# First loads ordered by need, first normalization in halves, late constants, last results stored tile by tile

## The diff under test

- The four DMAs of the key weights become two of 512 columns; all weight loads now wait for the second x tile.
- The load of x block 1 and of the value bias waits until both halves of the key weights have landed.
- The load of the core's own rows of group 0, the fp32 identity, the mask, the output scales and the four scale tables move from the start to block 1, output tile 21. Their waits are split and moved to the places of use.
- The first normalization runs on tiles 0 and 1, then on tiles 2 and 3. VectorE's memsets go ahead of it, and ScalarE does one square root on a dummy first.
- The last group's results are stored by SyncE's queue in eight DMAs of 256 KB, one per row tile and half, each as soon as VectorE has added it. The waits at the end are adapted.

```diff
     def sp(sync):
...
         sync.dma_start(out=bqk_c[:], in_=bqk_d).then_inc(s_bq, 16)
+        sync.wait_ge(s_wk[0], 16)
+        sync.wait_ge(s_wk[1], 16)
         sync.dma_start(out=xr[1][:], in_=x_blk(1)).then_inc(s_x, 16)
-        consts = [(bvb, bvb_d), (identf, identf_d), (maskt, mask_d), (s3b, s3b_d)]
-        for dst, src in consts + [(scc[nm], sc_d[nm]) for nm in scc]:
-            sync.dma_start(out=dst[:], in_=src).then_inc(s_const, 16)
-        sync.wait_ge(s_xt, xt_n(0, 3))
-        sync.dma_start(out=xr[0][:], in_=own(0)).then_inc(s_xl[0], 16)
+        sync.dma_start(out=bvb[:], in_=bvb_d).then_inc(s_bv, 16)
...
+                if a == 1 and r == 21:
+                    sync.wait_ge(s_xt, xt_n(0, 3))
+                    sync.dma_start(out=xr[0][:], in_=own(0)).then_inc(s_xl[0], 16)
+                    for dst, src in ((identf, identf_d), (maskt, mask_d)):
+                        sync.dma_start(out=dst[:], in_=src).then_inc(s_const, 16)
+                    for dst, src in [(s3b, s3b_d)] + [(scc[nm], sc_d[nm]) for nm in scc]:
+                        sync.dma_start(out=dst[:], in_=src).then_inc(s_fc, 16)
...
-        for i in range(2):
-            sync.wait_ge(s_out[i], 64)
+        b = NGRP - 1
+        for half in range(2):
+            for t in range(4):
+                sync.wait_ge(s_y, 8 * b + 4 * half + t + 1)
+                sync.dma_start(out=out_d[b * 512 + t * 128:b * 512 + (t + 1) * 128, half * 512:(half + 1) * 512],
+                               in_=xr[b % 2][:, t, half * 512:(half + 1) * 512]).then_inc(s_fin, 16)
+        sync.wait_ge(s_fin, 128)

     def pool(gp):
-        for s_, dst, src, parts in ((s_wk, wqk_bf[:, :, 1024:2048], wqk_d[:, 1024:2048], 4),
-                                    (s_wq, wqk_bf[:, :, 0:1024], wqk_d[:, 0:1024], 2),
-                                    (s_wv, wv_bf[:], wv_d, 2)):
+        gp.wait_ge(s_x0[1], 16)
+        for s_, dst, src in ((s_wk, wqk_bf[:, :, 1024:2048], wqk_d[:, 1024:2048]),
+                             (s_wq, wqk_bf[:, :, 0:1024], wqk_d[:, 0:1024]),
+                             (s_wv, wv_bf[:], wv_d)):
+            for h in range(2):
+                gp.dma_start(out=dst[:, :, h * 512:(h + 1) * 512],
+                             in_=src.rearrange("(i p) o -> p i o", p=128)[:, :, h * 512:(h + 1) * 512]).then_inc(s_[h], 16)
...
-        y_store(NGRP - 1)
-        for i in range(2):
-            gp.wait_ge(s_out[i], 64)
+        gp.wait_ge(s_out[0], 64)
+        gp.wait_ge(s_out[1], 32)

     def dve(vector):
...
-        for t in range(4):
-            vector.wait_ge(s_x0[t], 16)
-            ln_stat(0, xr[0], 2 * t)
-            ln_stat(0, xr[0], 2 * t + 1)
-        ln_var(0)
-        ln_nb(0)
+        vector.memset(rec4[1][:], 1.0).then_inc(s_warm, 1)
...
+        for h in range(2):
+            for t in (2 * h, 2 * h + 1):
+                vector.wait_ge(s_x0[t], 16)
+                ln_stat(0, xr[0], 2 * t)
+                ln_stat(0, xr[0], 2 * t + 1)
+            ln_var(0, 2 * h, 2 * h + 2)
+            ln_nb(0, h + 1, 2 * h, 2 * h + 2)
         for t in range(4):
             ln_copy(0, t, xn_fm[0], pt[t % 2])
-        vector.wait_ge(s_const, 16 * 8)

     def act(scalar):
...
-        ln_sqrt(0)
-        for t in range(4):
-            ln_tile(0, xr[0], xn_tm, t)
+        scalar.wait_ge(s_warm, 1)
+        scalar.activation(rstd4[1][:], rec4[1][:], AF.Sqrt)
+        for h in range(2):
+            ln_sqrt(0, h + 1, 2 * h, 2 * h + 2)
+            scalar.wait_ge(s_nb, h + 1)
+            ln_tile(0, xr[0], xn_tm, 2 * h)
+            ln_tile(0, xr[0], xn_tm, 2 * h + 1)
```

More of the change, by code:

```diff
@@ L134, in _build @@
     two = lambda name: [sem(f"{name}{i}") for i in range(2)]
-    s_id, s_bq, s_const, s_cast, s_ini = (sem(n) for n in ("s_id", "s_bq", "s_const", "s_cast", "s_ini"))
-    s_wk, s_wq, s_wv = [sem(f"s_wk{i}") for i in range(4)], two("s_wq"), two("s_wv")
+    s_id, s_bq, s_bv, s_const, s_fc = (sem(n) for n in ("s_id", "s_bq", "s_bv", "s_const", "s_fc"))
+    s_cast, s_ini, s_warm = sem("s_cast"), sem("s_ini"), sem("s_warm")
+    s_wk, s_wq, s_wv = two("s_wk"), two("s_wq"), two("s_wv")
     s_x0 = [sem(f"s_x0_{t}") for t in range(4)]
@@ L152, in _build @@
     s_mm3, s_yt, s_y = sem("s_mm3"), sem("s_yt"), sem("s_y")
-    s_out = two("s_out")
+    s_out, s_fin = two("s_out"), sem("s_fin")
     E_of = lambda g: 8 * g + 8
@@ L169, in _build @@
     xt_n = lambda i, t: 4 * i + t + 1
+    rs_n = lambda i: i + 2
     pmm_n = lambda a, r: NT * a + r + 1
@@ L257, in sp @@
                 sync.dma_start(out=wring[n % 3][:], in_=wall[u]).then_inc(s_w[n % 3], 16)
-        for i in range(2):
-            sync.wait_ge(s_out[i], 64)
-    def pool(gp):
-        for s_, dst, src, parts in ((s_wk, wqk_bf[:, :, 1024:2048], wqk_d[:, 1024:2048], 4),
-                                    (s_wq, wqk_bf[:, :, 0:1024], wqk_d[:, 0:1024], 2),
-                                    (s_wv, wv_bf[:], wv_d, 2)):
[L266 to L269, removed]
+        b = NGRP - 1
[5 more added lines that the diff above has]
+        sync.wait_ge(s_fin, 128)
+    def pool(gp):
+        gp.wait_ge(s_x0[1], 16)
[5 more added lines that the diff above has]
+                             in_=src.rearrange("(i p) o -> p i o", p=128)[:, :, h * 512:(h + 1) * 512]).then_inc(s_[h], 16)
         if not exact:
@@ L471, in pe @@
                 if r < 8:
-                    if a == 0 and r % 2 == 0:
-                        tensor.wait_ge(s_wk[r // 2], 16)
+                    if a == 0 and r % 4 == 0:
+                        tensor.wait_ge(s_wk[r // 4], 16)
                     for ic in range(8):
@@ L582, in ln_stat, with ln_var, ln_nb @@
             vector.bn_stats(stats[i % 2][:, k * 6:k * 6 + 6], xb[:, k // 2, k % 2 * 512:k % 2 * 512 + 512])
-        def ln_var(i):
+        def ln_var(i, t0=0, t1=4):
             p = i % 2
             vector.drain()
-            for t in range(4):
+            for t in range(t0, t1):
                 vector.bn_aggr(mv[p][:, 2 * t:2 * t + 2], stats[p][:, t * 12:t * 12 + 12])
             vector.drain()
-            vector.tensor_scalar_add(tmp4[p][:], mv[p][:].rearrange("p (t s) -> p t s", s=2)[:, :, 1], EPS)
+            vector.tensor_scalar_add(tmp4[p][:, t0:t1], mv[p][:].rearrange("p (t s) -> p t s", s=2)[:, t0:t1, 1], EPS)
             vector.drain()
-            vector.reciprocal(rec4[p][:], tmp4[p][:]).then_inc(s_rec, 1)
-        def ln_nb(i):
+            vector.reciprocal(rec4[p][:, t0:t1], tmp4[p][:, t0:t1]).then_inc(s_rec, 1)
+        def ln_nb(i, n, t0=0, t1=4):
             p = i % 2
-            vector.wait_ge(s_rstd, i + 1)
-            vector.scalar_tensor_tensor(nb4[p][:], mv[p][:].rearrange("p (t s) -> p t s", s=2)[:, :, 0], -1.0,
-                                        rstd4[p][:], ALU.mult, ALU.mult).then_inc(s_nb, 1)
+            vector.wait_ge(s_rstd, n)
+            vector.scalar_tensor_tensor(nb4[p][:, t0:t1], mv[p][:].rearrange("p (t s) -> p t s", s=2)[:, t0:t1, 0], -1.0,
+                                        rstd4[p][:, t0:t1], ALU.mult, ALU.mult).then_inc(s_nb, 1)
         def ln_copy(i, t, xn, bank):
@@ L742, in dve @@
                 if r == (8 if i < NBLK else 10):
-                    ln_nb(i)
+                    ln_nb(i, rs_n(i))
+                if r == 16 and a == 0:
+                    vector.wait_ge(s_bv, 16)
+                if r == 16 and a == 2:
+                    vector.wait_ge(s_const, 32)
                 if r >= 16:
@@ L764, in dve @@
                     next(more, None)
+        vector.wait_ge(s_fc, 16 * 5)
         vector.wait_ge(s_pmm, pmm_n(NBLK - 1, NT - 1))
@@ L785, in dve @@
                 ln_var(NBLK + b + 1)
-                ln_nb(NBLK + b + 1)
+                ln_nb(NBLK + b + 1, rs_n(NBLK + b + 1))
             y_out(b, 0)
@@ L794, in act, with ln_sqrt @@
     def act(scalar):
-        def ln_sqrt(i):
-            scalar.wait_ge(s_rec, i + 1)
-            scalar.activation(rstd4[i % 2][:], rec4[i % 2][:], AF.Sqrt).then_inc(s_rstd, 1)
+        def ln_sqrt(i, n, t0=0, t1=4):
+            scalar.wait_ge(s_rec, n)
+            scalar.activation(rstd4[i % 2][:, t0:t1], rec4[i % 2][:, t0:t1], AF.Sqrt).then_inc(s_rstd, 1)
         def ln_tile(i, xb, xnt, t):
-            if t == 0:
-                scalar.wait_ge(s_nb, i + 1)
+            if i > 0 and t == 0:
+                scalar.wait_ge(s_nb, rs_n(i))
             scalar.activation(xnt[:, t, :], xb[:, t, :], AF.Identity, scale=rstd4[i % 2][:, t:t + 1],
@@ L854, in act @@
                 if r == (7 if i < NBLK else 9):
-                    ln_sqrt(i)
+                    ln_sqrt(i, rs_n(i))
                 if r == 18 and a == 1:
@@ L861, in act @@
                     next(more, None)
+        scalar.wait_ge(s_fc, 16 * 5)
         for b in range(NGRP):
@@ L882, in act @@
             if b + 1 < NGRP:
-                ln_sqrt(NBLK + b + 1)
+                ln_sqrt(NBLK + b + 1, rs_n(NBLK + b + 1))
                 for t in range(4):
```

## The computation

```python
x = x + attn(_layernorm(x), Wqk, bqk, Wv, bv)       # 16 heads of 64, causal
x = x + ffn(_layernorm(x), w1, w2, h1, h2, w3)

def attn(x):
    query, key = split(x @ Wqk + bqk)               # Wqk 1024 x 2048
    value = x @ Wv + bv                             # Wv 1024 x 1024
    return softmax(causal(query @ key.T / 8)) @ value

def ffn(x):                                         # weights -1, 0 or 1, one scale per output
    h = silu((x @ w1.T) * w1_s) * ((x @ w2.T) * w2_s)       # 1024 -> 4096
    h = gelu((h @ h1.T) * h1_s)                             # 4096 -> 4096
    h = gelu((h @ h2.T) * h2_s)                             # 4096 -> 4096
    return (h @ w3.T) * w3_s                                # 4096 -> 1024
```

## Where the time went without the edit

| | before |
|---|---|
| timed runs, median (lowest to highest) | 3594.28 us (3260.72 to 3793.74) |
| profiled execution, its own time | 3212.89 us |
| span of the slowest core | 3211.1 us |
| spans of the 8 cores | 3206.3 to 3211.1 us |
| mean granted TensorE clock | 0.993 to 0.994 |
| TensorE matmul busy | 3111.5 us (97%) |
| VectorE, ScalarE, GpSimd busy | 35%, 49%, 6% |
| TensorE busy, 40:60 and 60:80 us | 13.24 and 13.29 us of 20 each |
| DMA share, 0:40, 40:60, 60:80, 80:100 us | 0.98, 1.15, 1.07, 0.29 |
| granted clock, the same stretches | 0.96, 0.74, 0.84, 0.99 |
| store of 1024 KB of results, issue to landing, median | 6.6 us |

### Its profile

One profiled execution on the slowest core, in us unless ns is written; L12 is line 12 of the kernel. 1 busy time (PEld: TensorE's weight loads), 2 busy tenths in 40 slices (PEclk: granted clock), 3 DMA queues, 4 the chain that ended last, 5 costly groups with the idle time before them and its releaser, 6 DMA issues.

```text
span 3210.6 us, 45119 instructions; the slowest of 8 cores (3206.3 to 3211.1 us)
## 1 busy us (share of the span) xinstructions
PE 3111.5 (97%) x16201; PEld 1388.6 (43%) x16514; DVE 1109.8 (35%) x1592; ACT 1572.9 (49%) x1739; POOL 177.5 (6%) x226
## 2 busy tenths in 40 slices
PE   4999999999999999999999999999999999999998
PEld 2544444444444444444444444444444444444443
DVE  2466721333333213444444313555555410000001
ACT  2355433665666136677777136777777522010110
POOL 2323210000000000000000000000000000000000
PEclk8999999999999999999999999999999999999999
DMA  9333264444444553444444653344443444444443
GB/s 204 133 112 99 80 193 168 145 145 151 152 145 150 192 187 130 149 158 142 147 138 145 210 184 131 135 143 164 149 145 108 143 163 151 157 147 155 155 147 130
DMA packets 84516, 480.26 MB, mean 150 GB/s; under 512 B 8528, under 2 KB 16976, under 8 KB 36688
## 3 DMA queue, kind: packets, MB, share of 16 engines
q1 hardware_dynamic: 59376, 394.53, 36.3%
q0 software_dynamic: 24928, 82.84, 8.9%
HBM read 454.27 MB, written 29.36 MB: 151 GB/s over the span
## 4 chain that ended last, share of the span: by engine, by line
PE 94%; DMA 2%; issue 1%; DVE 1%; ACT 1%; DVEq 0%; another core or an unknown queue 0%; POOL 0%; ACTq 0%; POOLq 0%; SPq 0%
PE pf L546 55%; PE psc L525 13%; PE psc L380 5%; PE pav L398 4%; PE pf L568 3%; PE psc L568 3%; PE pf L490 2%; PE pf L475 2%; DMA wqk_bf<-wqk 1%; PE pk L490 1%; PE pf L483 1%; PE pn L353 1%; PE pk L475 1%; PE pk L483 1%; PE pz L411 0%
## 5 line engine op out<-in xcount | busy, mean ns | idle before, releaser
L546 PE MATMUL pf<-bbuf,wring 128*128 128x512 bf16 x3987 | 900.0, 379 | 7.8 <-issue 2.9
L546 PE MATMUL pf<-abuf,wring 128*128 128x512 bf16 x3991 | 899.5, 379 | 8.0 <-issue 3.3
L646 DVE TENSOR_TENSOR sacc<-sacc,ptb 128x1024 f32<-128x1024 f32 (+3 forms) x576 | 605.1, 1051 | 412.2 <-ACT ptb L823 373.3
L823 ACT ACTIVATE ptb<-psc,mbp 128x1024 bf16<-128x1024 f32 (+3 forms) x640 | 599.1, 982 | 209.5 <-PE psc L380 203.1
L546 PEld LDWEIGHTS pf<-abuf,wring 128*128 128x128 bf16 x4096 | 388.6, 98 | 495.7 <-issue 44.4
L546 PEld LDWEIGHTS pf<-bbuf,wring 128*128 128x128 bf16 x4096 | 388.8, 98 | 493.0 <-issue 42.2
L525 PE MATMUL psc<-xn_fm,wring 128*128 128x512 bf16 x2008 | 440.7, 379 | 3.5 <-DVE vst L749 1.1
L823 ACT ACT_TABLE_LOAD x194 | 248.9, 1283 | 164.1 <-PE psc L380 160.6
L879 ACT ACT_TABLE_LOAD x190 | 243.8, 1283 | 154.9 <-PE pf L546 152.7
L525 PEld LDWEIGHTS psc<-xn_fm,wring 128*128 128x128 bf16 x2048 | 200.1, 98 | 243.2 <-issue 2.2
L869 ACT ACTIVATE ptb<-psc,c_s 128x512 bf16<-128x512 f32 x128 | 88.0, 687 | 267.1 <-PE psc L525 267.0
(11 more groups left out here) (89 smaller groups left out, 1540.8 us busy)
## 6 DMA issues: line engine op xcount, KB each, us to landing
wring<-wall SPq DMA_DIRECT2D x352, 1024.0 KB, 4.8
xr<-x_kv SPq DMA_DIRECT2D x8, 2048.0 KB, 10.8
k_sp<-kst POOLq DMA_DIRECT2D x8, 1024.0 KB, 5.1
v_sp<-vst POOLq DMA_DIRECT2D x8, 1024.0 KB, 5.8
out<-xr POOLq DMA_DIRECT2D x8, 1024.0 KB, 6.6
kb<-k_sp POOLq DMA_DIRECT2D x8, 1024.0 KB, 5.9
vb<-v_sp POOLq DMA_DIRECT2D x8, 1024.0 KB, 7.3
xr<-x_kv POOLq DMA_DIRECT2D x3, 2048.0 KB, 13.4
```

What stands on the lines that cost most here:

```text
L546: ins = tensor.matmul(pf[oc % 2][:], wt[:, ic, :], src[:, ic, :], start=(ic == 0), stop=(ic == 31))
L646: vector.tensor_tensor(sacc[:, :, aw:512], sacc[:, :, aw:512], p_[:, :, aw:512], ALU.add).then_inc(s_sac, 1)
L823: scalar.activation(halves(ptb[:, (m - 1) % NP, :])[:, :, aw:512], halves(sc_buf(m)[:])[:, :, aw:512], AF.Exp, scale=0.125, bias=mbp[:, n: ...
```

## Forecast, written ahead of the run

TensorE, 97% busy, was taken as the bound over the whole span, with the change acting only on the first 80 us and last 11. 3212.9 - 10 - 5 = 3198 us; the forecast was 3199 us, range 3186 to 3262.

## Timing with the edit

The edit saved 0.73% of the run time.

With the whole change the median of 10 runs is 3194.77 us (3192.64 to 3521.74), against 3233.8 us (3211.65 to 3793.74) for 10 runs of the kernel before. The ratio is 0.9927 with a 95% interval of 0.9905 to 0.9950. That is a ratio of 0.994; the 0.9927 above is a little further from 1, which two executions of the kernel before near 3234 us would explain.

The account below looks back on a forecast made before the run.

Parts of the forecast that it names:

- Step 1: Start, block 0: 2.8 MB less in front of the last value weights, at 3.5 us per MB, saves 9 to 10 us.
- Step 2: Start, key weight loads: wider pieces have fewer packets, put at 3 us saved as an estimate.
- Step 3: Start, weight loads: starting them behind the second x tile gives 2 us back.
- Step 4: Start, block 0: earlier normalization moves the first matmul from 26.35 us, but is hidden, as the value weights still come last.
- Step 5: End, 10.8 us behind the last addition, mostly a 1024 KB store: 256 KB left and SyncE's issue take 5 us off.
- Step 6: Block 1: the late loads fall where the DMA engines are under 60% busy, and cost nothing.
- The rival: Start and first attention: idle DMA engines and late loads eat the gain, add some 10 us, 3218 us; no chance of its own.

## Afterwards

### Why the prediction was right, and where a step of it missed

The prediction was 3199 us within 3186 to 3262, as a sum of 10 us at the start and 5 us at the end. Measured were 3194.77 us (median of all runs), ratio 0.9927 (0.9905 to 0.9950). Below, block 1 is the second 512 rows of the projection, whose first matmul marks the end of the start.

**The main cause.** Two idle stretches were shortened, and TensorE's work stayed as it was (3111.5 and 3112.1 us busy on the same core). In the first, TensorE waits for the last piece of projection weights behind a stream of loads that keeps the DMA engines full. The core's own rows and the constants were taken out of that stream. With only these loads moved the kernel took 3205.5 us beside 3214.6, 9.1 us less, about half of the gain of 18 to 19 us. In the second, the program waits for the last store and then at the closing barrier, where it ends and each engine waits for the others. With only the stores changed it took 3207.1 us, 7.5 us less. The two make 16.6 us of the gain.

**Step 1, the start is bound by the bytes in front of the last piece of value weights: right.** 2.8 MB at 3.5 us per MB were priced at 9 to 10 us. With these loads alone moved, block 1 started at 83.4 us in the mean of the cores and not at 93.3, so 9.9 us.

**Step 2, wider key pieces save 3 us: too much.** Alone they took 1.3 us off the mean of the cores' spans and nothing that can be seen off the slowest core (3214.9 us beside 3214.6).

**Step 3, weights that wait for the second x tile cost 2 us: not in the mean, but the idle stretch behind it is there on half of the cores.** Without the load waits the whole change took 3194.0 us, and block 1 started at 79.9 us in the mean and not at 79.8. With them the DMA engines of four cores ran almost empty from 11 to 13 us (DMA share 0.07 to 0.15), and block 1 started at 81.5 us there; on the other four they were busy (0.93 to 1.08), and it started at 78.2 us. Why these four were ahead of the 79.9 us stays open. Steps 2 and 3 were both put too high in the mean, with opposite signs, so their sum (1 us) did no harm; that was luck.

**Step 4, the earlier first matmul is hidden: right within 1 us.** The first key matmul came 5.1 us earlier (20.7 us, 25.8 before), and it took the load waits for that as much as the halves: without the waits it was back at 25.8 us, with the normalization in one piece at 22.9 us. With the normalization put back in one piece block 1 started 1.1 us later, less than the start moves by itself (93.3 and 91.6 us in two executions with the same start). The held-back x block 1 even made a new stall of 7.25 us of TensorE, among the output tiles of queries, and it was hidden in the same way: TensorE waited 4.2 us more for the value weights afterwards. In all the start gave 13.4 us on the mean core, where 10 were forecast; late loads (9.9), wide pieces (1 to 2) and normalization (up to 1) make 12 to 13 of it, and what is left is below what these numbers scatter by.

**Step 5, 5 us at the end: the term that was mis-sized, with its cause named wrongly.** The prediction took most of the 10.8 us behind the last addition for a 1024 KB store. The store itself took 4.6 us from issue to landing, and 5.5 us followed in which SyncE, with the store landed, waited at the closing barrier. The length of that wait hung on GpSimd. From the start of the last addition to the end of the span it was 11.4 us; with the same two 1024 KB stores issued and awaited by SyncE 5.3 us; with eight of 256 KB 3.1 us. So the engine was worth 6.1 us and the size 2.2 us; the prediction named both, but gave the two together 5 us. With GpSimd issuing the stores but not waiting for them it was 8.8 us: part of its closing time then runs beside the store. What GpSimd does in that closing time no trace shows. The Trainium skill, page "DMA: Bandwidth & Descriptors", section "Anatomy of one DMA — SWDGE (gpsimd) path", gives a DMA issued by GpSimd a fixed time of about 2.0 us plus its bytes at 436 GB/s, which as an estimate from that page is 4.4 us for 1024 KB. The trace agrees nearly, with 4.6 us. From SyncE's queue 1024 KB took 4.2 us and 256 KB 2.0 us.

**Step 6, the late loads cost nothing where they went: right.** From the start of block 1 to the last addition the kernel took 3104.7 us in the mean with them alone moved, and 3104.8 before. With the whole change the DMA share of the stretch in which they fall rose to 0.64 and 0.78 on two cores (120 to 160 us; 0.55 before, 130 to 170 us), and TensorE was busy for 39.9 and 39.7 us of the 40.

**The rival,** by which idle DMA engines at the start and late loads in the way of the first attention would end at 3218 us, didn't come true. The idle DMA engines did occur, for about 2 us on four of the eight cores, but block 1 still started 13.4 us earlier in the mean; the late loads measure zero.

**What the sum didn't hold:** in the profiled executions the slowest core gained 17.3 us and the mean core 21.2. The metric is that of the slowest core, and after the change the cores ended 10 us apart, 5 before; the distance varies from 4.2 to 10.0 us between executions. Block 1 started 77.3 to 81.7 us into the span from core to core, and from there to the last addition it took 3103.4 to 3109.0 us (3103.5 to 3105.5 before), with a mean granted clock of 0.997 at the lower end and 0.995 at the upper.

**How much of the number was luck:** the sum had 15 us, with both terms too small (10 for 13.4 and 5 for 8.3 us in the mean). It came within 4 us of the time (3198 and 3194.77 us) partly because the slowest core gained less than the mean one, for which the sum had no term. The 3199 us of the forecast are 1 us more than the sum, without a reason. The range reached up to 3262 us, as the timed runs before began at 3260.72 us, so lying inside it says little; the steps say more.

### What to carry to other kernels

Where loads keep the DMA engines full and the last piece gates the work, price a change by the bytes that leave from in front of that piece; reordering the bytes that stay, or starting the first matmul earlier, moved waits about here and not the mean end. Loads that wait for another load can leave the DMA engines idle, and this can hit only some of the cores, so look at each. Look at what follows the last landing, too: where an engine's queue waits at the closing barrier with its data landed, let another engine issue and await the last store, and only then cut that store into pieces. Read such gains on all cores, since a gain in the mean can be lost on the slowest one.

### What the runs showed of the hardware that wasn't expected

- A program whose GpSimd waits for its own last DMA ended 5.5 us after that wait; where GpSimd doesn't wait, 6.8 us after the issue of the DMA. With SyncE alone issuing the last stores and waiting for them it ended 0.2 us after SyncE's last wait.
- The DMA engines' share for a packet of GpSimd's casting queue can be worked out from the windows: before, from 20 to 45 us with the key weights in pieces of 256 columns, and after, from 15 to 41 us in pieces of 512.

```profile
q0 software_dynamic: 3275, 1.74, 61.7%
```

```profile
q0 software_dynamic: 3099, 3.12, 87.0%
```

That is 61.7% of 25 us x 16 engines over 3275 packets, 75 ns each, and 87.0% of 26 us x 16 over 3099, 117 ns each. Twice the bytes for 1.6 times the time should give about 4 us at the start; only 1 to 2 us came. The two windows differ in more than the size, though: SyncE's queue took 49.7% beside the small pieces and 22.4% beside the large ones.
